# Attention scores and row maxima in four 32-column TensorE tiles, and group loads issued piece by piece

## The edit

Each score matmul and each matmul of a maxima job, 128 output rows before, becomes four matmuls of 32 output rows each (a quarter of the stationary operand's columns, the whole moving operand), written to the four quarters of the same PSUM tile; the last one signals. And the 12 pieces of q and k for the group after next, and its values, are no longer issued at once when a group starts, but one every third step, from step 2 to step 38, each behind a wait for the values products of two steps before.

```diff
--- before.py
+++ after.py
@@ -30,6 +30,7 @@
 QUADS = B * H // GH
 QB = H // GH
 KT = S // P
+COLS = P // 4
 VW = DH + 1
 VROWS = 32
 PARTS = 3
@@ -399,6 +400,7 @@
 STEP_COST = 96
 Z_LAG = 3
 TURN_LAG = 4
+LOAD_EVERY = 3
 BEFORE = NA + 1
 USES = NM + 2 + CB
 assert USES % RING == 0
@@ -477,13 +479,20 @@
     return ring_base(n) + at + 1
 
 
+QK_LOADS = [(w, i) for w in range(2) for i in range(len(TERMS))]
+
+
+def load_rows(sp, qk_scr, n, buffers, w, i):
+
+    dst, loaded = buffers[w], buffers[2]
+    rows = qk_scr[w].rearrange("s b (g h d) t -> s (b g) d h t", g=QB, d=DH)
+    sp.dma_start(dst[DH * i:DH * (i + 1), :, :], rows[TERMS[i][w], n]).then_inc(loaded, 16)
+
+
 def load_qk(sp, qk_scr, n, buffers):
 
-    qs, ks, loaded = buffers
-    for w, dst in ((0, qs), (1, ks)):
-        rows = qk_scr[w].rearrange("s b (g h d) t -> s (b g) d h t", g=QB, d=DH)
-        for i, term in enumerate(TERMS):
-            sp.dma_start(dst[DH * i:DH * (i + 1), :, :], rows[term[w], n]).then_inc(loaded, 16)
+    for w, i in QK_LOADS:
+        load_rows(sp, qk_scr, n, buffers, w, i)
 
 
 HT = HID // P
@@ -638,13 +647,17 @@
 
                 def group(n, r, u, has_prev, has_next):
 
-                    if has_prev:
-                        sp.wait_ge(pv_done, NS * n)
-                    if not isinstance(n, int) or n + 2 < QUADS:
-                        load_qk(sp, qk_scr, n + 2, (qs[(u + 2) % 3], ks[(u + 2) % 3], qk_loaded[(u + 2) % 3]))
-                        load_v(n + 2, (u + 2) % 3)
+                    loads = not isinstance(n, int) or n + 2 < QUADS
                     done = ring_base(n)
-                    for jobs in ring_jobs(has_prev, has_next):
+                    for s, jobs in enumerate(ring_jobs(has_prev, has_next)):
+
+                        k, left = divmod(s - 2, LOAD_EVERY)
+                        if loads and left == 0 and 0 <= k <= len(QK_LOADS):
+                            sp_alone.wait_ge(pv_done, NS * n + s - 1)
+                            if k == len(QK_LOADS):
+                                load_v(n + 2, (u + 2) % 3)
+                            else:
+                                load_rows(sp, qk_scr, n + 2, (qs[(u + 2) % 3], ks[(u + 2) % 3], qk_loaded[(u + 2) % 3]), *QK_LOADS[k])
                         for job in uses(jobs):
                             done = done + 1
                             if job[0] == "z":
@@ -729,8 +742,9 @@
                         for h, t, k0, keys, _, at in MAXIMA[job[1]]:
                             for k1 in range(0, keys, CH):
                                 w = min(CH, keys - k1)
-                                ins = pe.matmul(pair[:, at + k1:at + k1 + w], qs[of][0:KROWS, h, t * P:(t + 1) * P],
-                                                ks[of][0:KROWS, h, k0 + k1:k0 + k1 + w], start=True, stop=True)
+                                for q in range(0, P, COLS):
+                                    ins = pe.matmul(pair[q:q + COLS, at + k1:at + k1 + w], qs[of][0:KROWS, h, t * P + q:t * P + q + COLS],
+                                                    ks[of][0:KROWS, h, k0 + k1:k0 + k1 + w], start=True, stop=True)
                         ins.then_inc(ring_ready, 1)
                     if job[0] == "turn":
                         pe.wait_ge(negm_ready, 2 * (n + job[2]) + job[1] + 1)
@@ -747,8 +761,11 @@
                     q0 = CH - width(c, j)
                     if s > 0 or h > 2 or not (isinstance(n, int) and n == 0):
                         pe.wait_ge(exp_done, GH * (NS * n + s) + h - 2)
-                    pe.matmul(sc[bank(u, s, h)][:, q0:], ks[u][:, h, j * P:(j + 1) * P], qs[u][:, h, c * CH + q0:(c + 1) * CH],
-                              start=True, stop=True).then_inc(sc_ready, 1)
+                    for k in range(0, P, COLS):
+
+                        ins = pe.matmul(sc[bank(u, s, h)][k:k + COLS, q0:], ks[u][:, h, j * P + k:j * P + k + COLS], qs[u][:, h, c * CH + q0:(c + 1) * CH],
+                                        start=True, stop=True)
+                    ins.then_inc(sc_ready, 1)
 
                 def values(n, r, u, s):
                     c, j = STEPS[s]
```

## The program it belongs to

```python
xn = layernorm(x)
Q, K, V = heads(xn @ WQ + bQ), heads(xn @ WK + bK), heads(xn @ WV + bV)   # b, 16, 2048, 16
scores = einsum('bhqd,bhkd->bhqk', Q, K) / 4
A = softmax(where(causal, scores, -1e5), axis=-1)
Z = einsum('bhqk,bhkd->bhqd', A, V)
attn = einsum('bhsd,de->bse', Z, WO) + 16 * bO
h = gelu(xn @ W1.T + scale * (xn @ m1[b]) + b1)     # m1, m2: outer products of 16 tokens
ffn = h @ W2.T + scale * (h @ m2[b].T) + b2
return x + attn + ffn
```

## Baseline

| | |
|---|---|
| time, median of 3 | 2561.05 us (2558.63 to 2561.27) |
| profiled execution, its own time | 2562.39 us |
| its span | 2560.8 us, 45077 instructions |
| TensorE busy (matmul) | 2414.8 us (94%), 13088 matmuls |
| VectorE busy | 1675.5 us (65%) |
| ScalarE busy | 1398.9 us (55%) |
| score matmuls, L750 | 733.4 us busy, 2560 of 353 ns |
| ring matmuls, L732 | 720.6 us busy, 2752 of 346 ns |
| values matmuls, L766 | 595.4 us busy, 5120 of 537 ns |
| the 96 loads of q pieces, from issue to landing | 8.6 us median; k pieces 18.8 us |

### Profiler output for the unedited kernel

How to read it: one execution, slowest core, us unless ns; L and a number is a source line. 1 busy time by engine, 2 the same in 40 slices (tenths; PEclk the granted TensorE clock), 3 DMA queues, 4 the chain that set the end, 5 groups by cost and what they waited for, 6 DMA issues and landing times. The chain is left out here.

```text
span 2560.8 us, 45077 instructions
## 1 busy us (share of the span) xinstructions
PE 2414.8 (94%) x13088; PEld 965.2 (38%) x13088; DVE 1675.5 (65%) x3383; ACT 1398.9 (55%) x2950; POOL 418.0 (16%) x835
## 2 busy tenths in 40 slices
PE   7995699999999999999999999999999899999999
PEld 4552123333333333333332333333332255656566
DVE  6775688888878888788887888888886011111111
ACT  4441166667766767667676666667767621111110
POOL 4550401010110101111010110101111140303000
PEclk9996599999999999999999999999999999999999
DMA  6889803140421404134040431404000122211211
GB/s 202 260 253 200 127 6 49 23 67 5 65 39 34 65 7 66 26 47 64 6 67 7 64 41 31 67 5 65 9 6 9 64 73 66 83 66 66 66 66 33
DMA packets 110749, 164.05 MB, mean 64 GB/s; under 512 B 14450, under 2 KB 90628, under 8 KB 110532
## 3 DMA queue, kind: packets, MB, share of 16 engines
q1 hardware_dynamic: 107780, 156.18, 29.3%
q0 software_dynamic: 1248, 4.28, 0.6%
q10 hardware_dynamic: 1504, 0.92, 0.1%
HBM read 100.90 MB, written 60.29 MB: 63 GB/s over the span
## 5 line engine op out<-in xcount | busy, mean ns | idle before, releaser
L710 ACT ACTIVATE pr<-sc 128x512 f32<-128x512 f32 (+3 forms) x2560 | 1174.7, 539 | 593.9 <-PE sc L750 589.1
L823 DVE CUSTOM_DVE_ANT_0 ring<-ring,mask 128x640 f32<-128x640 f32 (+7 forms) x1024 | 901.2, 908 | 135.3 <-PE ring L732 122.1
L732 PE MATMUL ring<-ks,qs 96*128 96x512 bf16 (+3 forms) x2752 | 720.6, 346 | 60.8 <-DVE mx L823 24.6
L750 PE MATMUL sc<-qs,ks 99*128 99x512 bf16 (+3 forms) x2560 | 733.4, 353 | 32.3 <-ACT pr L710 14.5
L766 PE MATMUL pv<-pr,vq 128*17 128x512 f32 (+3 forms) x5120 | 595.4, 537 | 10.1 <-POOL pr L683 10.1
L821 DVE TENSOR_REDUCE mx<-ring 128x1 f32<-128x896 f32 (+4 forms) x512 | 489.1, 955 | 118.0 <-PE ring L732 110.4
L683 POOL TENSOR_SCALAR_AFFINE_SELECT pr<-pr 128x256 f32<-128x256 f32 x512 | 207.9, 406 | 1516.3 <-ACT pr L710 1512.6
L750 PEld LDWEIGHTS sc<-qs,ks 99*128 99x128 bf16 x2560 | 212.3, 97 | 591.0 <-ACT pr L710 445.2
L732 PEld LDWEIGHTS ring<-ks,qs 96*128 96x128 bf16 x2752 | 223.4, 98 | 465.8 <-DVE mx L823 183.9
L1033 DVE TENSOR_TENSOR y<-ps_y,x_res 128x256 f32<-128x256 f32 x64 | 27.1, 424 | 441.2 <-PE ps_y L988 441.2
L950 ACT ACTIVATE g<-ps_h,b1c 128x512 f32<-128x512 f32 x128 | 87.9, 687 | 391.2 <-PE ps_h L967 391.2
(11 more groups left out here) (64 smaller groups left out, 853.6 us busy)
## 6 DMA issues: line engine op xcount, KB each, us to landing
qk_scr<-parts SPq DMA_DIRECT2D x64, 384.0 KB, 4.8
qs<-qk_scr SPq DMA_DIRECT2D x96, 256.0 KB, 8.6
ks<-qk_scr SPq DMA_DIRECT2D x96, 256.0 KB, 18.8
v_scr<-vp SPq DMA_DIRECT2D x64, 136.0 KB, 3.2
vq<-v_scr SPq DMA_DIRECT2D x16, 544.0 KB, 23.3
x_in<-in_x SPq DMA_DIRECT2D x16, 512.0 KB, 4.0
xnT_scr<-xnT SPq DMA_DIRECT2D x16, 512.0 KB, 2.7
zn_scr<-zn SPq DMA_DIRECT2D x64, 128.0 KB, 1.7
```

Of the source, the lines that this page charges most:

```text
L710: nc.scalar.activation(pr[h // 2][s % 2][:, h % 2, q0:], sc[bank(u, s, h)][:, q0:], ACT.Exp).then_inc(exp_done, 1)
L732: ins = pe.matmul(pair[:, at + k1:at + k1 + w], qs[of][0:KROWS, h, t * P:(t + 1) * P], ks[of][0:KROWS, h, k0 + k1:k0 + k1 + w], start=True ...
L750: pe.matmul(sc[bank(u, s, h)][:, q0:], ks[u][:, h, j * P:(j + 1) * P], qs[u][:, h, c * CH + q0:(c + 1) * CH], start=True, stop=True).then_ ...
L823: ins = nc.vector.tensor_tensor_reduce(out=piece, in0=piece, in1=mask[:, MW - keys:MW], scale=1.0, scalar=NEG, op0=ALU.add, op1=ALU.max, a ...
```

## Timing with the edit

Faster: a run takes 3.3% less time than it did.

The changed kernel takes 2475.41 us (median of 4, 2474.19 to 2476.37), the kernel before beside it 2559.84 us (median of 4, 2555.91 to 2561.27). The ratio is 0.9674, 95% interval 0.9663 to 0.9686: 84.4 us or 3.3% faster. The forecast was 2456 us, with a range of 2415 to 2545.

The account below looks back on a forecast made before the run. The prediction took TensorE to bound the attention stage: 640 steps x 0.23 us of seams, 147 us at most, of which two thirds to three quarters, about 105 us, come out, giving 2456 us, range 2415 to 2545.

Parts of the forecast that it names:

- TensorE sets the pace: Attention stage, 1000 to 1300 us: TensorE busy 290.65 of 300 us, VectorE 248.39, ScalarE 204.56.
- 0.23 us a step lies in the seams: Both sides of the values matmuls: 0.09 us before, about 0.14 us not columns, gone once scores and maxima share their mode.
- 147 us as the upper bound: Attention stage: 16 groups of 40 steps, 640 x 0.23 = 147 us at most to be gained.
- four tiles cost no stream time: Score and maxima matmuls: four tiles should cost no stream time, as the values' four tiles already run side by side.
- The strongest way to the other side: TensorE's scores and maxima: issuing or fetching four pairs slower than 0.22 us costs 160 us or more, about 2590 us; slower 0.12.
- the narrow ones: Narrower score and maxima matmuls: would lose more than the wide ones, which take perhaps 0.25 us in place of 0.22.
- a quarter to a third of the 147 us would be lost: Attention stage: two thirds to three quarters of the 147 us comes out, about 105 us.
- VectorE's total, 83% of the time: Attention stage: VectorE at 83% would reach 91% with the stage 9% shorter; its two ring buffers make TensorE wait more.
- move transfers that nothing waits for; I give them nothing: Loads spread over the group: they move transfers that nothing waits for, so no gain was counted.
- The rival in the forecast: TensorE's scores and maxima, four times the loads and matmuls: slower issuing or fetching gives about 2590 us; slower 0.12.

## Looking back

### Why the prediction was right

The main cause of the 84 us is the one that was forecast. Before, TensorE changed between full matmuls and 32-column ones twice a step, on both sides of the values products, at about 0.10 us on the way in and 0.12 us on the way out. With scores and maxima in 32-column tiles too, values of 512 columns hold the engine 0.86 us where it was 0.98, and a ring job ahead of them 0.38 where it was 0.48. Worked out over the starts of all TensorE records between 700 and 1800 us, seams and stops fell from 0.262 to 0.073 us a step; over 640 steps that is 121 us, of which some 36 us came back as waits. (The whole attention stage, first to last values matmul, went from 1723 to 1637 us, 86 us; the stretch of 700 to 1800 us taken for all of it would give 93.) The mechanism was tested from the other side: with only the scores in tiles, so that every passage to a ring job is a change of form, the kernel took 2635 us (ratio 1.030), and with only the maxima in tiles 2594 us (1.014). Were tiles faster in themselves, each of these had to be faster than before. Nor is it the change of type between bf16 scores or maxima and float32 values: that is still there after the change, and the gap on it is 0.002 us on the way in and 0.008 on the way out. The 84 us need the spread loads too: they gain nothing by themselves, but with the same tiles and the loads in one burst the kernel took 2620 us.

Point by point:

- That TensorE sets the pace and that 0.23 us a step lies in the seams, 147 us as the upper bound: the forecast read 0.09 us ahead of the values and 0.14 behind them; the two seams measured 0.10 and 0.12 us and are gone. But 121 us and not 147 came out of seams and stops. A part came back at once, as seams around the transposes, which stay full: from a score to a transpose 0.105 us in the median, 0.003 before, five times a group. With those between and behind the transposes that is about 0.024 us a step, 15 us in all.
- That four tiles cost no stream time: right. Columns take 2.22 us a step in both kernels, and full tiles of 512 columns follow each other every 0.22 us with four instructions or with one. The strongest way to the other side, four pairs of weight load and matmul issued slower than in 0.22 us, which was to give about 2590 us (its own terms, 160 us against 147, give 2574, and the rest was left to the narrow ones), did not come: even four tiles of 128 columns start 0.055 us after the four before (1037.14 to 1037.25 us for two such sets).
- That a quarter to a third of the 147 us would be lost: it was 43%, since 84 us came out. This is the term that was mis-sized. Some 26 of the missing 63 us are the difference between the 147 and the 121 us that came out. Of the rest, 640 steps give back 13 us to ScalarE (its wait grew from 0.082 to 0.103 us a step) and 23 us to VectorE (0.105 to 0.141). The forecast named VectorE's total, 83% of the time, as the reason. That reason is not shown: with 205 us of VectorE's plain row maxima taken out of both kernels the distance between them stayed 85 us. TensorE waits at single points, where a score needs the bank of an exponential or a ring job the buffer of a masked maximum, and a step that gets shorter meets these points earlier. The two kernels that added seams show the same exchange backwards: of 0.249 us a step that came in, 0.122 us was paid by waits that vanished.
- That the loads "move transfers that nothing waits for; I give them nothing": this step failed, and only the fact that both halves of the change came together hid it. The spread loads alone are worth nothing (2559.6 us, ratio 1.001, 1.000 to 1.002). But the tiles with the loads still in one burst took 2620.1 us (1.0243), 145 us more than the whole change. The argument looked for someone who waits for the data of the loads; it did not ask what else uses the DMA engines. The tiles more than double the bytes of fetched instructions (1.79 to 3.82 MB), a 16 KB fetch is needed every 7.5 us, and behind a burst that fills the DMA engines for nearly 30 us it comes up to 19.3 us after the one before: TensorE stopped for 6.8 us in the middle of a set of tiles, and at each of the 28 stops it went on 1.2 to 1.9 us after such a fetch had ended. The stops add up to 104.1 us (112.8 against 8.7), and the granted clock was 0.78 in one and 0.88 behind it, which by the estimate from the clock's records cost a further 35 us over the attention. The rival in the forecast did say "issuing or fetching", but priced it as a slower rate of issue and not as a stop behind other transfers.

Was the forecast right for the right reason? For the seams yes, nearly to their sizes. For the loads no, and there it was lucky: the step that gave them nothing would have passed the tiles without the spread loads just as well, and that kernel's 2620 us lie outside the range. What stays open: whether the fetch is held by the depth of the burst or by the share of the DMA engines that it takes (closer spacings of the loads were not tried), and how the 36 us of new waits divide once ScalarE and the masked maxima are relieved too.

### What to carry to other kernels

Look at the forms of the matmuls in their order: a narrow matmul among full ones costs a seam on either side, here 0.1 us each, and a full matmul cut into four column tiles costs nothing in columns, so bring all of a stage into one form or leave it; with half of it in tiles this kernel was slower than with none. When a change multiplies instructions, look at what else the DMA engines do when the next fetch is due, and keep large loads from starting all at once. And a saving on the engine that sets the pace comes out short by the waits that it moves into, here 36 of 121 us; the count of gaps whose releaser ended just before tells more of them than the busy shares do.

### What the runs showed of the hardware that was not expected

- TensorE can run dry of instructions in the middle of straight code: with the 13 loads of a group in one burst it stood still for up to 7.4 us with nothing but "issue" behind it. In the stop of 6.84 us the DMA share was 1.04, and TensorE resumed 1.4 us after a 16 KB instruction fetch (started at 782.19, 1.61 us long) had ended; 4 MB within 34 us had delayed that fetch to 19.3 us after the one before. All 28 stops of that kernel end 1.2 to 1.9 us after such a fetch.
- The granted clock was 0.78 in that stop and 0.88 in the 15 us behind it, then 1.00. The records have it at the lower level, 1.2 GHz, from 781.9 to 788.7 us, when TensorE had stood still since 778.4 us. Beside each of the 13 stops of over 5 us stands such a stretch, of 6.8 or 10.2 us; the kernel's mean is 0.954, the changed kernel's 0.973.
- Four 32-column tiles with contraction over 96 to 99 rows, each streaming the whole moving operand, stream as fast as one full matmul (mean of one 351 ns in place of 353). The Trainium skill (TensorE: Matmul & The Clock Gate, Measured speedup vs the span model) gives 2.38 times for three column tiles of 512 columns; here, in a steady stream, four overlap fully, as the 0.22 us from one set to the next shows.
- The Trainium skill (TensorEngine Tiling (Array Packing), Key Properties) says that a change of tiling mode drains the engine. The trace agrees and gives the size: between 700 and 1800 us of the kernel before, 0.094 us in the median from a full ring matmul into the values and 0.13 us from the values to a full matmul; in the changed kernel, where the form stays, 0.002 and 0.008 us.
